# A fp32 decoder on one core: a softmax mask moved into matmuls, and part of a recurrence moved to GpSimd

**Trace summary.** One profiled execution on the slowest core, in us unless ns is written; L12 is line 12 of the kernel. 1 busy time (PEld: TensorE's weight loads), 2 busy tenths in 40 slices (PEclk: granted clock), 3 DMA queues, 4 the chain that ended last, 5 costly groups with the idle time before them and its releaser, 6 DMA issues. The chain is left out here.

```text
span 2668.1 us, 45019 instructions
## 1 busy us (share of the span) xinstructions
PE 2193.6 (82%) x18439; PEld 1684.2 (63%) x18439; DVE 1815.3 (68%) x3155; ACT 1408.4 (53%) x2249; POOL 346.8 (13%) x164
## 2 busy tenths in 40 slices
PE   7986268999999999999851697999999756788855
PEld 4665146777777777777740356999998533455633
DVE  5766657888877778888659534444444878688487
ACT  4654146666666666666535323545455346455347
POOL 0000112222322223222200240000000001100201
PEclk9998678999999999999985899999999877999977
DMA  3000021122122212112221462111100000000000
GB/s 144 2 1 13 15 75 52 53 59 58 49 57 62 79 49 58 51 57 54 45 90 47 151 182 73 44 27 47 36 31 0 5 12 0 11 1 1 17 1 32
DMA packets 159506, 122.82 MB, mean 46 GB/s; under 512 B 117728, under 2 KB 145120, under 8 KB 152800
## 3 DMA queue, kind: packets, MB, share of 16 engines
q1 hardware_dynamic: 156256, 116.00, 14.3%
q0 software_dynamic: 3072, 4.33, 0.9%
HBM read 102.62 MB, written 17.66 MB: 45 GB/s over the span
## 5 line engine op out<-in xcount | busy, mean ns | idle before, releaser
L1543 DVE SCALAR_TENSOR_TENSOR ctx_chan<-l1a_raw,l1a_cw,ctx_chan 128x1024 f32<-128x1024 f32 x192 | 230.8, 1277 | 19.7 <-ACT ctx_chan L1394 18.6
L1156 PE MATMUL banks<-x_chan,l1a_wp 128*128 128x512 f32 x512 | 230.5, 604 | 5.2 <-DMA l1a_wp<-in_l1a_wp_dram 5.2
L1120 POOL TENSOR_TENSOR l1a_sq<-ctx_chan 128x1024 f32<-128x1024 f32 x16 | 152.3, 9516 | 356.4 <-ACT ctx_chan L1398 356.4
L1156 PEld LDWEIGHTS banks<-x_chan,l1a_wp 128*128 128x128 f32 x512 | 98.0, 194 | 117.0 <-issue 110.8
L2644 PE MATMUL banks<-x_chan,more_weights_ahead 128*128 (+1 forms) x1024 | 121.1, 277 | 2.1 <-ACT l2a_ready L2500 2.1
L2644 PEld LDWEIGHTS banks<-x_chan,more_weights_ahead 128*128 128x128 f32 x1024 | 119.5, 194 | 3.8 <-issue 1.6
L1193 PE MATMUL banks<-l1a_wo,l1a_oT 128*128 128x256 f32 x512 | 121.1, 385 | 0.0
L1141 POOL TENSOR_TENSOR l1a_al<-l1a_aT,l1a_outer 128x1024 f32<-128x1024 f32 x32 | 74.8, 2358 | 328.6 <-DVE l1a_aT L1603 328.6
L2664 PE MATMUL banks<-l2a_wo,l2a_oT 128*128 128x256 f32 x512 | 113.2, 379 | 0.0
L1164 PE MATMUL banks<-l1a_wz,x_chan 128*128 128x256 f32 x512 | 113.1, 379 | 0.0
L1164 PEld LDWEIGHTS banks<-l1a_wz,x_chan 128*128 128x128 f32 x512 | 97.2, 190 | 19.6 <-issue 7.2
(11 more groups left out here) (624 smaller groups left out, 5766.8 us busy)
## 6 DMA issues: line engine op xcount, KB each, us to landing
ctx_tok<-l1a_rows_mem SPq DMA_DIRECT2D x16, 1024.0 KB, 6.7
l1a_sq<-l1a_norm_mem SPq DMA_DIRECT2D x16, 1024.0 KB, 4.5
ctx_chan<-in_ctxT_dram SPq DMA_DIRECT2D x3, 2048.0 KB, 16.9
l1f_wgu<-in_l1f_wgu_dram SPq DMA_DIRECT2D x4, 1408.0 KB, 11.0
moe_sums<-l1x_zero SPq DMA_DIRECT2D x2, 2176.0 KB, 16.5
ctx_tok<-in_ctx_dram SPq DMA_DIRECT2D x2, 2048.0 KB, 11.4
l1a_wp<-in_l1a_wp_dram SPq DMA_DIRECT2D x8, 512.0 KB, 3.6
l1f_wgu<-moe_sums SPq DMA_DIRECT2D x8, 512.0 KB, 8.2
```

What stands on the lines that cost most here:

```text
L1120: P.tensor_tensor(sq[:, 0, :], conv[:, 0, :], conv[:, 0, :], ALU.mult).then_inc(s["k_squared"], 1)
L1156: mm = MM(ps[:, 2 * (u % 2) + q, :], wp[:, c, u * 128:(u + 1) * 128], g.xT[:, c, t0:t0 + 512], start=c == 0, stop=c == 1)
L1543: V.scalar_tensor_tensor(t, raw[:, u, :, j:j + S], cw[:, c, j:j + 1], t, ALU.mult, ALU.add).then_inc(s["conv_done" if step == 2 else "conv ...
```

**Starting point.**

- median of 3 runs: 2669.89 us (2664.01 to 2674.75)
- profiled execution, its own time: 2669.89 us
- profiled execution, span: 2668.1 us
- TensorE matmul busy: 2193.6 us (82%)
- VectorE busy: 1815.3 us (68%)
- ScalarE busy: 1408.4 us (53%)
- GpSimd busy: 346.8 us (13%)
- layer 1 recurrence, 1389 to 1480 us: TensorE, VectorE, ScalarE, GpSimd busy: 10.72, 85.73, 43.03, 0.00 us
- layer 2 attention, 1641 to 2060 us: TensorE, VectorE, ScalarE, GpSimd busy: 412.48, 183.95, 214.93, 0.00 us

**Computes.**

```python
def _sink_window_mask(t):
    q, k = pos[:, None], pos[None, :]
    return (k <= q) & ((k < SINK) | (k >= q - WINDOW + 1))

scores = einsum('bhtd,bhsd->bhts', q, k_full) / sqrt(HEAD_DIM)
ms = where(mask, scores, floor)
ex = exp(ms - max(ms)) * mask
attn = ex / maximum(sum(ex), 1e-09)
out = einsum('bhts,bhsd->bhtd', attn, v_full).reshape(b, t, N_HEADS * HEAD_DIM) @ wo.T
```

**Modification.** In the recurrence, VectorE computes the arguments of `new` and `old` (with add and min or max, for all tokens of a half) instead of ScalarE. GpSimd computes `new * ctx` (`qv`) of both halves and the last addition of the denominator of half 0. The row of `fv` shares the memory of `gap`, the copy of the decay slopes for half 1 comes later on ScalarE, and VectorE's maximum, gap and arguments of half 1 come ahead of the last addition of the numerator of half 0.

In the attention, a bf16 copy of the mask, four times side by side, is multiplied by a bf16 identity into each score bank ahead of the scores, which are then added to it. VectorE takes the row maximum straight from PSUM and writes the scores less the maximum; ScalarE takes one exponential for 8 heads; VectorE sums the rows. ScalarE's copy of the next keys and values comes after the exponentials instead of before them.

```diff
--- before.py
+++ after.py
@@ -1777,11 +1777,10 @@
         decay, gap, fresh, keep, num, den, qv = (L.sb(n, [128, TOK]) for n in "decay gap fresh keep num den qv".split())
         old, new = (L.sb(n, [128, DC, TOK]) for n in "old new".split())
         top, aa, bb = (L.sb(n, [128, TOK + 1]) for n in "top aa bb".split())
-        fv = L.sb("fv", [128, TOK])
-        less = L.sb("less", [128, DC])
+        fv = gap
         zero = L.sb("zero", [128, D])
-        s = L.sem_set("loaded next_loaded zeroed sums_cleared wd_loaded exped slopes_made knots_made slopes chain top_made fresh_arg keep_arg new_arg old_arg fresh_made keep_made new_made old_made "
-                      "fv_made a_scanned b_scanned qv_made num_made den_made den_ln den_inverted y_made y_turned added "
+        s = L.sem_set("loaded next_loaded zeroed sums_cleared wd_loaded exped slopes_made slopes chain top_made fresh_arg keep_arg new_arg old_arg fresh_made keep_made new_made old_made "
+                      "fv_made a_scanned b_scanned qv_made num_made old_den den_made den_ln den_inverted y_made y_turned added "
                       "ln_stats ln_mean ln_sqrt ln_out x_turned x_turned_out")
         ps = g.ps
         START = -1.0e38
@@ -1810,6 +1809,14 @@
         @block.gpsimd
         def _(pool):
             nc.gpsimd.memset(zero[:], 0.0).then_inc(s["zeroed"], 1)
+            for c in range(DC):
+                pool.wait_ge(s["new_made"], c + 1)
+                if c:
+                    pool.wait_ge(s["num_made"], 1)
+                nc.gpsimd.tensor_tensor(qv[:], new[:, c], g.memT[:, c, :], ALU.mult).then_inc(s["qv_made"], 1)
+                if c == 0:
+                    pool.wait_ge(s["old_den"], 1)
+                    nc.gpsimd.tensor_tensor(den[:], den[:], new[:, c], ALU.add).then_inc(s["den_made"], 2)
 
         @block.tensor
         def _(pe):
@@ -1844,16 +1851,13 @@
                 A(fresh[:], fresh[:], ACT.Exp).then_inc(s["fresh_made"], 1)
                 act.wait_ge(s["keep_arg"], c + 1)
                 A(keep[:], keep[:], ACT.Exp, scale=-1.0).then_inc(s["keep_made"], 1)
+                act.wait_ge(s["new_arg"], c + 1)
+                A(new[:, c], new[:, c], ACT.Exp).then_inc(s["new_made"], 1)
+                act.wait_ge(s["old_arg"], c + 1)
+                A(old[:, c], old[:, c], ACT.Exp, scale=-1.0).then_inc(s["old_made"], 1)
                 if c == 0:
                     slopes(1)
-                    act.wait_ge(s["knots_made"], 1)
-                A(new[:, c], gap[:], ACT.Relu, bias=less[:, c:c + 1], scale=-1.0).then_inc(s["new_arg"], 1)
-                A(old[:, c], gap[:], ACT.Relu, bias=tf[:, c:c + 1]).then_inc(s["old_arg"], 1)
-                act.wait_ge(s["new_arg"], c + 1)
-                A(new[:, c], new[:, c], ACT.Exp, scale=-1.0).then_inc(s["new_made"], 1)
-                act.wait_ge(s["old_arg"], c + 1)
-                A(old[:, c], old[:, c], ACT.Exp, scale=-1.0).then_inc(s["old_made"], 1)
-                if c:
+                else:
                     A(g.scratch[:], g.ones[:, 0:1], ACT.Ln)
                 for h in range(2):
                     act.wait_ge(s["den_made"], 2 * c + h + 1)
@@ -1892,8 +1896,15 @@
                 V.tensor_scalar(fresh[:], gap[:], w, 0.0, ALU.subtract, ALU.min).then_inc(s["fresh_arg"], 1)
                 V.tensor_scalar(keep[:], gap[:], w, 0.0, ALU.subtract, ALU.max).then_inc(s["keep_arg"], 1)
 
+            def weights_of_output(c):
+                u = tf[:, c:c + 1]
+                V.tensor_scalar(new[:, c], gap[:], u, 0.0, ALU.add, ALU.min).then_inc(s["new_arg"], 1)
+                V.tensor_scalar(old[:, c], gap[:], u, 0.0, ALU.add, ALU.max).then_inc(s["old_arg"], 1)
+
             def scans(c):
                 v.wait_ge(s["fresh_made"], c + 1)
+                v.wait_ge(s["new_arg"], c + 1)
+                v.wait_ge(s["old_arg"], c + 1)
                 V.tensor_tensor(fv[:], fresh[:], g.memT[:, c, :], ALU.mult).then_inc(s["fv_made"], 1)
                 v.wait_ge(s["keep_made"], c + 1)
                 V.tensor_tensor_scan(bb[:, now], keep[:], fresh[:], 0.0, ALU.mult, ALU.add).then_inc(s["b_scanned"], 1)
@@ -1910,22 +1921,23 @@
 
             v.wait_ge(s["exped"], 1)
             V.tensor_scalar(td[:], td[:], -1.0, None, ALU.mult).then_inc(s["slopes_made"], 1)
-            V.tensor_scalar(less[:], tf[:], -1.0, None, ALU.mult).then_inc(s["knots_made"], 1)
             link(V.memset(aa[:, 0:1], 0.0))
             link(V.memset(bb[:, 0:1], 0.0))
             link(V.memset(top[:, 0:1], START))
             find_gap(0)
             weights_of_state(0)
+            weights_of_output(0)
             scans(0)
+
+            v.wait_ge(s["fresh_arg"], 1)
             v.wait_ge(s["old_made"], 1)
-            link(V.tensor_tensor(den[:], old[:, 0], bb[:, 0:TOK], ALU.mult))
-            V.tensor_tensor(den[:], den[:], new[:, 0], ALU.add).then_inc(s["den_made"], 2)
-            V.tensor_tensor(qv[:], new[:, 0], g.memT[:, 0, :], ALU.mult).then_inc(s["qv_made"], 1)
+            V.tensor_tensor(den[:], old[:, 0], bb[:, 0:TOK], ALU.mult).then_inc(s["old_den"], 1)
             link(V.tensor_tensor(num[:], old[:, 0], aa[:, 0:TOK], ALU.mult))
+            find_gap(1)
+            weights_of_state(1)
+            weights_of_output(1)
             v.wait_ge(s["qv_made"], 1)
             V.tensor_tensor(num[:], num[:], qv[:], ALU.add).then_inc(s["num_made"], 1)
-            find_gap(1)
-            weights_of_state(1)
             scans(1)
             v.wait_ge(s["num_made"], 1)
             v.wait_ge(s["den_inverted"], 2)
@@ -1936,7 +1948,6 @@
             for h in range(2):
                 link(V.tensor_tensor(piece(den, h), piece(old[:, 1], h), bb[:, h * HALF_TOK:(h + 1) * HALF_TOK], ALU.mult))
                 V.tensor_tensor(piece(den, h), piece(den, h), piece(new[:, 1], h), ALU.add).then_inc(s["den_made"], 1)
-            V.tensor_tensor(qv[:], new[:, 1], g.memT[:, 1, :], ALU.mult).then_inc(s["qv_made"], 1)
             for n in range(QUADS):
                 add_quad(n)
             v.wait_ge(s["qv_made"], 2)
@@ -2413,6 +2424,7 @@
         wq, wk, wv = (g.ahead[f"l2a_{n}"] for n in "wq wk wv".split())
         wo = L.sb("wo", [128, HEADS, D])
         maskf = L.sb("maskf", [128, 128])
+        maskb = L.sb("maskb", [128, 4, 128], BF16)
         xi = L.sb("xi", [128, DC, 128])
         qT = L.sb("qT", [128, HEADS, 128])
         kT = L.sb("kT", [128, KV, 128])
@@ -2420,12 +2432,12 @@
         ready = L.sb("ready", [128, KV, 128])
         oT = L.sb("oT", [128, HEADS, 128])
         rsum = L.sb("rsum", [128, HEADS])
-        masked = L.sb("masked", [128, HEADS, 128])
+        shifted = L.sb("shifted", [128, HEADS, 128])
         probs = L.sb("probs", [128, HEADS, 128])
         probsT = L.sb("probsT", [128, HEADS, 128])
         rowmax = L.sb("rowmax", [128, HEADS])
-        s = L.sem_set("loaded w_loaded next_loaded staged queries keys values q_out k_out v_out vals_moved scores maxed "
-                      "masked lowered exped rs normed probs_turned probs_out pv o_out out added "
+        s = L.sem_set("loaded w_loaded next_loaded mask_made staged queries keys values q_out k_out v_out vals_moved scores maxed "
+                      "shifted exped summed rs normed probs_turned probs_out pv o_out out added "
                       "wr_loaded w_summed w_floored w_scaled w_spread wt_loaded w_rows w_divided w_rounded w_quantised restored "
                       "ln_stats ln_mean ln_var ln_sqrt ln_inverted ln_out x_turned x_turned_out")
         ps = g.ps
@@ -2491,8 +2503,6 @@
 
             def kv_out(i):
                 act.wait_ge(s["keys"], i + 1)
-                if not (isinstance(i, int) and i == 0):
-                    act.wait_ge(s["scores"], i * 2)
                 A(kT[:], ps[:, 4, :].rearrange("p (h n) -> p h n", h=KV), ACT.Copy).then_inc(s["k_out"], 1)
                 if not (isinstance(i, int) and i == 0):
                     act.wait_ge(s["vals_moved"], i)
@@ -2504,18 +2514,16 @@
                 A(heads(qT, h), next_banks(h), ACT.Copy).then_inc(s["q_out"], 1)
 
             def exps(i, h):
-                act.wait_ge(s["lowered"], i * 2 + (h + 1))
-                for k in range(h * HALF_HEADS, (h + 1) * HALF_HEADS):
-                    ins = A(probs[:, k, :], masked[:, k, :], ACT.Exp, bias=rowmax[:, k:k + 1], scale=128 ** -0.5, accum_out=rsum[:, k:k + 1])
-                ins.then_inc(s["exped"], 1)
+                act.wait_ge(s["shifted"], i * 2 + (h + 1))
+                A(heads(probs, h), heads(shifted, h), ACT.Exp, scale=128 ** -0.5).then_inc(s["exped"], 1)
 
             def step(i, first, last):
                 if not last:
                     stage(i + 1)
+                exps(i, 0)
+                exps(i, 1)
                 if not last:
                     kv_out(i + 1)
-                exps(i, 0)
-                exps(i, 1)
                 for h in range(2):
                     act.wait_ge(s["probs_turned"], i * 2 + (h + 1))
```

(13 more changed lines are left out.)

**Predicted.** TensorE was taken to bound the layer 2 attention, VectorE the layer 1 stage. 2669.9 + 15 (mask matmuls) + 1 (key copy) + 10 (recurrence) made about 2695 us; predicted 2694 us, range 2675 to 2706, slower 0.78.

**Outcome.** Slower: a run takes 0.77% more time than it did.

| | before | after |
|---|---|---|
| median of 10 runs | 2667.33 us (2658.99 to 2678.20) | 2688.99 us (2679.20 to 2697.20) |
| profiled execution, span | 2668.1 us | 2678.2 us |
| recurrence, from its first table load to the first GpSimd memset of the next stage | 98.49 us | 107.65 us |
| attention, from the load of its mask to the first transpose for the next stage | 428.7 us | 443.4 us |
| VectorE, ScalarE, GpSimd busy in the recurrence | 85.86, 47.48, 0.31 us | 96.35, 39.91, 22.16 us |

The kernel became slower: ratio 1.0077, 95% interval 1.0060 to 1.0092, +21.7 us by the medians. The two stages that the change touches grew by 9.2 and 14.7 us, 23.9 us in sum.

What follows compares the result with a forecast made beforehand.

Steps and rivals of the forecast that it cites:

- the last 2 us down to 2694: Closing sentence of the sum: 2 us taken off for GpSimd's partial progress, beside a sum of about 2695 us; predicted 2694 us.
- The attention is bound by TensorE: Layer 2 attention: TensorE busy 362.00 of 362.00 us at full clock, so nothing taken off VectorE or ScalarE shortens a tile.
- Mask matmuls, forecast +15 us: Layer 2 attention: four added mask matmuls hold the matmul stream 0.95 us in each of 16 tiles, about +15 us.
- The later key copy: Layer 2 attention: copying the next keys later may add about 1 us in tile 0, nothing in full tiles.
- The recurrence, forecast +10 us: Layer 1 stage, VectorE the limit: second half's exponentials start about 1447 instead of 1434.51, +12 us, mostly kept; +10 in sum.
- The step that failed: Layer 1 stage: GpSimd's product and add end near 1440 beside VectorE's two-input passes; ScalarE's reciprocal waits, delaying the second half.
- VectorE's own passes: Layer 1 stage: VectorE loses three two-input passes of 2.29 us, gains four of 1.28 us: -1.8 us, some bubbles fill.
- The strongest way to the other side: GpSimd progresses during scans, layer 1 gains 4 us, edge attention tiles give back 5 us: 2676 us; "same" had chance 0.18.

**Why the prediction was right, and where a step of it was wrong.**

The kernel went from 2667.33 to 2688.99 us (+21.7 us); the forecast was 2694 us, slower. It was added up from 2669.9 us before, +15 us for the mask matmuls, +1 us for a later copy of the keys and +10 us for the recurrence, which makes 2695.9 us; for the last 2 us down to 2694 it has no term. The main causes of the measured outcome are two, each measured apart. First, 64 mask matmuls were added to a TensorE that was already busy 362.00 of 362.00 us: without them, and with all else of the attention changed, the stage falls from 443.4 to 430.0 us. Second, three VectorE scans wait for GpSimd passes that hold memory access both need: with these passes on VectorE instead, the recurrence falls from 107.6 to 101.4 us. What is left over is small: the recurrence stays 2.9 us above the 98.5 us of before, and the attention 1.3 us above its 428.7 us.

**The attention is bound by TensorE, so relief of ScalarE and VectorE is worth nothing: right.** ScalarE's busy time in the full tiles fell from 182.62 to 120.78 us; the tile with the new work order but no mask matmuls took 26.45 us, exactly as before.

**Mask matmuls, forecast +15 us: right mechanism, priced somewhat high.** The runs give 13.4 us, 0.21 us for each of 64. The forecast took 0.95 us for four from another stage, from the start of the first to the start of the matmuls behind them. There the four, of 0.38 us each, together take 1.03 us, so they start 0.22 us apart, and the last one holds the stream 0.30 us, as matmuls of another kind follow; in the stream of the attention four cost 0.85 us. The Trainium skill, page "TensorE: Matmul & The Clock Gate", section "Back-to-back issue gap", gives N / 2.4 + 2.5 ns at the full clock as the gap of an isolated matmul of N columns, and about 131 ns a matmul of 512 columns in a sustained stream. By the first, an estimate from the page is 0.216 us for 512 columns and 13.8 us for 64; the trace agrees with it, with 0.22 us from the start of a mask matmul to the start of the scores behind it, and not with the 131 ns.

**The later key copy costs about 1 us in tile 0 and nothing elsewhere: right in the place, and the size is open within 1.5 us.** TensorE waited 4.91 us for that copy in tile 0, where before it waited 1.33 us for it and 2.30 us for the probabilities:

```profile
1653.20 5.87 PE L2653 MATMUL banks<-x_chan,more_weights_ahead 128*128 128x128 f32 x32 [4.91 <-ACT l2a_ready L2510]
```

Without the mask matmuls the stage is 430.0 us, 1.3 us above the 428.7 us of before, and no full tile waits. But in three traces whose attention was not changed at all the stage took 427.1 us, 1.5 us less than in the trace of before, and against them 2.8 us are left. TensorE's clock makes that difference, in the opening of the stage or in tile 0: there, behind the same wait of 2.30 us, the same 32 matmuls took 5.36 us in one trace and 3.74 us in another, at granted clocks of 0.67 and 1.00. In the changed kernel they took 5.87 us behind the wait of 4.91 us (row above), at 0.62. The forecast priced the wait and left out the clock.

**The recurrence, forecast +10 us, measured +9.2 us: the size came out near by luck, the mechanism was wrong.** The step that failed said that GpSimd would starve beside VectorE's two-input passes, that its sum would be ready only some 54 us into the stage, and that ScalarE, waiting for that sum, would start the second half's exponentials late. It was read from one GpSimd product of 10.03 us beside a run of VectorE passes of 1.2 us. In this stage VectorE was the one held. GpSimd's first product took 4.76 us, as good as undisturbed (4.68 us for the same work), and the scan beside it 8.73 instead of 4.42 us. GpSimd's sum was ready 41.4 us into the stage; ScalarE did wait 17.42 us for it, but had inverted it by 1418.80, before VectorE offered the next argument (exponential at 1421.57, after 2.77 us idle). That wait lay off the path and cost nothing. The sum that holds is: +12.6 us of held scans, -6.9 us for three passes taken off VectorE, +4.8 us for four argument passes, and -1.6 us of waits filled, +8.9 us, against 9.2 us measured. The first two terms, 5.7 us together, are shown by the run with GpSimd's passes on VectorE, which was 6.2 us shorter; the last two are read from the starts of the passes and from the waits of 0.78 and 0.79 us in the trace of before.

What the forecast and the runs have in common is exclusion: while an instruction of one engine holds the access to memory, the other engine stands still. The forecast had the wrong engine standing. The Trainium skill, page "SBUF — State Buffer", section "Who interferes with whom", states that VectorE and GpSimd share a port pair under an exclusive lock, that whoever issues first has it for the whole instruction, and that an instruction of VectorE with two inputs in SBUF contends with a GpSimd instruction that reads SBUF. The trace agrees: the overlaps of 4.45, 4.17 and 4.37 us reappear as 4.31, 4.03 and 4.25 us in the scans, and with GpSimd's passes cut in two they came in six pieces of about 2 us, 12.1 us in all. On the order it does not agree everywhere: the GpSimd product issued at 1427.47 had to let a scan go first that began at 1429.44.

**VectorE's own passes, forecast -1.8 us and some filled waits: right, but small beside what they were traded for.** Without its 12.6 us of held scans the stage would have shrunk by 3.4 us, an estimate (107.65 - 12.6 against 98.49). The forecast never set the 6.9 us of passes that GpSimd took over against the time that GpSimd takes from VectorE. And the arguments that VectorE took over from ScalarE gained nothing by themselves: with all passes on VectorE and these arguments on it too, the stage took 101.4 us, against 98.5 us before.

**The strongest way to the other side** (no wait on GpSimd, and 5 us back from shorter softmax chains at the edge tiles): did not come. GpSimd did progress during scans, as this way supposed, but at VectorE's cost, which it had at nothing. At the edges the chain did shorten on ScalarE, but VectorE took over the row sums; the last tile's second transposes still waited 0.63 us for its normalised probabilities, 1.21 us before, so 0.6 us came back there.

**What to carry to other kernels.**

Before giving work to an idle engine, ask what it shares with the busy one. A pass moved here from VectorE to GpSimd, with both its inputs in on-chip memory, held VectorE's scans for 4.2 us, nearly its own length of 4.7 us, and that is more than the 2.29 us that the pass cost VectorE. Cutting it in pieces moved the stall and hardly shrank it (12.1 against 12.6 us in all). No run here shows a pass that was free; whether one that meets idle VectorE time would be is open. And in a stage where one engine is busy all the time, every instruction added to that engine is paid in full by its start-to-start time, here 0.21 us for a mask matmul of 0.38 us, and what was taken off the others was worth nothing.

**What the runs showed of the hardware that was not expected.**

- A VectorE scan (4.42 us undisturbed) and a GpSimd pass (4.7 us) do not slow each other by degrees: one of them stands still. A scan of 8.73 us is one that waited. With the passes cut in two, the first half pass took 2.60 us and the second, issued at 1413.97 beside the scan, 6.45 us.
- Which one waits depends on the place. GpSimd's product that was issued at 1427.47, during a two-input VectorE product, did not get its turn when that product ended at about 1429.5; the next scan ran in 4.42 us, and GpSimd moved only when that scan had ended (10.68 us in all). GpSimd's addition at 1407.04 was issued during such a product as well, and did get its turn when that ended at about 1409: it took 6.41 us, and the scan behind was held. In an earlier stage of the same kernel a GpSimd product issued at 482.85 took 10.03 us, waiting through some six two-input VectorE passes on end. In the run with GpSimd's passes cut in two the turn changed after each scan. What decides at which boundary the turn changes stays open.
